# Set-up of a recurrence and expert kernel: small copies to ScalarE, decay tiles to GpSimd, two row statistics moved

**Trace summary.** One profiled execution on the slowest core, in us unless ns is written; L12 is line 12 of the kernel. 1 busy time (PEld: TensorE's weight loads), 2 busy tenths in 40 slices (PEclk: granted clock), 3 DMA queues, 4 the chain that ended last, 5 costly groups with the idle time before them and its releaser, 6 DMA issues.

```text
span 756.4 us, 9770 instructions
## 1 busy us (share of the span) xinstructions
PE 700.0 (93%) x3362; PEld 340.9 (45%) x3362; DVE 499.6 (66%) x840; ACT 389.8 (52%) x632; POOL 94.6 (12%) x109
## 2 busy tenths in 40 slices
PE   3466479999999999999999999999999999999998
PEld 2355364444444444444444444444444444444443
DVE  6999966997855765566557655665576556444443
ACT  5679867835546543654454436544554356433430
POOL 2455480202000200020002000110002000000000
PEclk9557769999999999999999999999999999999999
DMA  9300005201100300030003000200011000000112
GB/s 320 128 1 0 1 1 178 73 1 57 56 0 1 112 0 1 2 111 1 1 1 111 1 1 0 82 31 0 0 55 55 0 0 0 1 0 1 56 69 98
DMA packets 17108, 30.44 MB, mean 40 GB/s; under 512 B 800, under 2 KB 2984, under 8 KB 17072
## 3 DMA queue, kind: packets, MB, share of 16 engines
q1 hardware_dynamic: 16896, 29.89, 11.4%
q10 hardware_dynamic: 176, 0.09, 0.0%
HBM read 25.78 MB, written 4.19 MB: 40 GB/s over the span
## 4 chain that ended last, share of the span: by engine, by line
PE 85%; DVE 7%; ACT 3%; issue 2%; DMA 1%; POOL 0%; SPq 0%; DVEq 0%; POOLq 0%; ACTq 0%
PE ps L1560 15%; PE ps L1559 15%; PE ps L1558 15%; PE ps L1584 11%; PE ps L1588 11%; PE ps L1586 11%; DVE arena_t L912 2%; DMA xa<-in_x_dram 1%; PE ps L1499 1%; PE ps L1500 1%; PE ps L1501 1%; DVE arena_t L922 1%; DVE ps L904 1%; DVE bn L877 1%; DVE xa L929 0%
## 5 line engine op out<-in xcount | busy, mean ns | idle before, releaser
L1558 PE MATMUL ps<-arena_y,arena_v 128*128 128x512 f16 x512 | 194.0, 379 | 0.0
L1559 PE MATMUL ps<-arena_y,arena_v 128*128 128x512 f16 x512 | 194.0, 379 | 0.0
L1560 PE MATMUL ps<-arena_y,arena_v 128*128 128x512 f16 x512 | 194.0, 379 | 0.0
L1297 DVE SCALAR_TENSOR_TENSOR arena_v<-arena_t,scale,arena_v 128x512 f16<-128x512 f32 x112 | 86.3, 770 | 118.1 <-ACT arena_v L818 118.1
L1246 DVE SCALAR_TENSOR_TENSOR xa<-ps,rwd,xa 128x512 f32<-128x512 f32 x128 | 95.7, 748 | 66.5 <-PE ps L1560 66.0
L814 ACT ACTIVATE arena_t<-arena_t,bias,gsc 128x512 f32<-128x512 f32 x84 | 67.9, 808 | 100.5 <-DVE arena_t L1333 53.1
L818 ACT ACTIVATE arena_v<-arena_t,scale 128x512 f16<-128x512 f32 x112 | 80.8, 722 | 5.0
L1558 PEld LDWEIGHTS ps<-arena_y,arena_v 128*128 128x128 f16 x512 | 50.1, 98 | 60.8 <-DVE arena_v L1212 0.3
L1560 PEld LDWEIGHTS ps<-arena_y,arena_v 128*128 128x128 f16 x512 | 50.1, 98 | 60.4
L1559 PEld LDWEIGHTS ps<-arena_y,arena_v 128*128 128x128 f16 x512 | 50.1, 98 | 60.2
L578 POOL TENSOR_TENSOR arena_s<-stage 128x512 f32<-128x512 f32 x7 | 8.9, 1268 | 372.8 <-DMA stage<-in_L_ffn_w_dram 341.4
(11 more groups left out here) (218 smaller groups left out, 1127.5 us busy)
## 6 DMA issues: line engine op xcount, KB each, us to landing
stage<-in_L_ffn_w_dram SPq DMA_DIRECT2D x15, 1024.0 KB, 5.1
arena_v<-in_ctx_dram SPq DMA_DIRECT2D x4, 1024.0 KB, 14.0
out_dram<-xa SPq DMA_DIRECT2D x16, 256.0 KB, 2.0
xa<-in_x_dram SPq DMA_DIRECT2D x3, 1024.0 KB, 11.8
xa<-in_x_dram SPq DMA_DIRECT2D x4, 256.0 KB, 3.8
stage<-in_L_ffn_w_dram SPq DMA_DIRECT2D x4, 256.0 KB, 3.4
b2b<-in_L_ffn_b_dram SPq DMA_DIRECT2D x2, 256.0 KB, 6.4
b1rows<-in_L_ffn_b_dram ACTq DMA_DIRECT2D x1, 64.0 KB
```

The source lines that it names most:

```text
L1297: nc.vector.scalar_tensor_tensor(hl[:, n, f, :], g32[:, slot, :], scale[:, par, HID:HID + 1], hh[:, n, f, :], ALU.mult, ALU.subtract).then ...
L1558: nc.tensor.matmul(psB[t], hid_h, w2h[:, par, f, :], start=(f == 0), stop=False)
L1559: nc.tensor.matmul(psB[t], hid_h, w2l[:, par, f, :], start=False, stop=False)
L1560: last = nc.tensor.matmul(psB[t], hid_l, w2h[:, par, f, :], start=False, stop=(f == FT - 1))
```

**Starting point.**

| | before |
|---|---|
| median of three runs | 758.12 us (757.0 to 759.23) |
| the profiled execution: time, span | 758.23 us, 756.4 us |
| TensorE matmul busy | 700.0 us, 93% of the span |
| VectorE busy | 499.6 us, 66% |
| ScalarE busy | 389.8 us, 52% |
| GpSimd busy | 94.6 us, 12% |
| granted TensorE clock, mean of the span | 0.955 |
| VectorE busy from 20 to 30 us of the span | 9.93 us of 10 |
| VectorE busy from 40 to 50 us | 9.97 us of 10 |
| TensorE matmul busy from 140 to 756 us | 613.04 us of 616 |

**Task.**

```python
def step(carry, kv_t):                       # one token, 512 channels, 8 sequences of 256
    aa, bb, pp = carry
    kt, vt = kv_t
    ww = u + kt                              # u = time_first
    q = jnp.maximum(pp, ww)
    e1 = jnp.exp(pp - q)
    e2 = jnp.exp(ww - q)
    y_t = (e1 * aa + e2 * vt) / (e1 * bb + e2)
    ww2 = pp + w                             # w = -exp(time_decay)
    ...
x = x + wkv(time_decay, time_first, layernorm(x), ctx)
h = layernorm(x)
router_logits = h @ gate_w.T
_, sel = top_k(router_logits.sum(axis=0), 2)
rw = softmax(router_logits[:, sel], axis=1)
g = gelu(einsum('nd,kdf->knf', h, w1[sel]) + b1[sel][:, None, :])
y = einsum('knf,kfd->knd', g, w2[sel]) + b2[sel][:, None, :]
x = x + einsum('nk,knd->nd', rw, y)
```

**Change tried.** The copy of the decay and bonus columns out of PSUM, and the copies of the gate columns and of the first bias, go from VectorE to ScalarE. The four `decay` tiles are made by GpSimd, and the scans of the first four units wait for them. On VectorE the five small operations of the bonus chain now stand between the statistics of tile 1 and of tile 2. ScalarE makes `edec`, `dcol` and the two float16 identities first. The statistics of tiles 8 and 9, which stood in steps 0 and 1, follow behind the numerator of unit 0 in step 1.

```diff
--- before.py
+++ after.py
@@ -240,7 +240,7 @@
         c_rowsT = sem("c_rowsT")
         c_edec = sem("c_edec")
         c_dcol = sem("c_dcol")
-        c_dve = sem("c_dve")
+        c_decay = sem("c_decay")
         c_bonus = sem("c_bonus")
         c_gateT = sem("c_gateT")
         c_g3 = sem("c_g3")
@@ -534,6 +534,10 @@
 
             for t in (1, 3):
                 first_norm(t)
+            pool.wait_ge(c_pool, 5)
+            pool.wait_ge(c_dcol, 1)
+            for j in range(CT):
+                nc.gpsimd.tensor_scalar(decay[:, j, :], mask[:, :], dcol[:, j:j + 1], None, ALU.mult).then_inc(c_decay, 1)
 
             pool.wait_ge(c_g3, 1)
             nc.gpsimd.tensor_copy(g3[:, :, 0, :], gT[:, :, :]).then_inc(c_g3, 1)
@@ -665,19 +669,25 @@
                 nc.scalar.activation(xh[:, :, t * P:(t + 1) * P], psX[t % 2].rearrange("p (k n) -> p k n", k=CT),
                                      ACT.Copy, scale=X_SCALE).then_inc(xh_ready, 1)
 
-            first_rstd(0)
-
+            act.wait_ge(c_rowsT, 1)
+            nc.scalar.activation(cols[:, :], psM[:, 0:2 * CT], ACT.Copy).then_inc(c_cols, 1)
             act.wait_ge(c_cols, 1)
             nc.scalar.activation(edec[:, :], cols[:, 0:CT], ACT.Exp).then_inc(c_edec, 1)
-            first_norm(0)
             act.wait_ge(c_edec, 1)
             nc.scalar.activation(dcol[:, :], edec[:, :], ACT.Exp, scale=-1.0).then_inc(c_dcol, 1)
+            nc.scalar.activation(identh[:, :], ident[:, :], ACT.Copy).then_inc(c_idh, 1)
+            nc.scalar.activation(nidenth[:, :], ident[:, :], ACT.Copy, scale=-1.0).then_inc(c_idh, 1)
+            first_rstd(0)
+            first_norm(0)
             first_norm(2)
+            act.wait_ge(c_gateT, 1)
+            nc.scalar.activation(gT[:, :, :], psM[:, 64:64 + CT * E].rearrange("p (k e) -> p k e", k=CT),
+                                 ACT.Copy).then_inc(c_g3, 1)
+            nc.scalar.activation(b1T[:, :, :].rearrange("p e f -> p (e f)"), psM[:, 128:256],
+                                 ACT.Copy).then_inc(c_ready, 1)
             act.wait_ge(c_bonus, 5)
             nc.scalar.activation(ebonus[:, :], bonus[:, :], ACT.Exp).then_inc(c_bonus, 1)
             first_rstd(1)
-            nc.scalar.activation(identh[:, :], ident[:, :], ACT.Copy).then_inc(c_idh, 1)
-            nc.scalar.activation(nidenth[:, :], ident[:, :], ACT.Copy, scale=-1.0).then_inc(c_idh, 1)
             for s in range(STEPS):
                 if at(s, LAG_HIGH) is not None and not (at(s, LAG_RESIDUAL) is not None
                                                         and at(s, LAG_RESIDUAL) > TILES - 6):
@@ -907,6 +917,8 @@
 
                 j = u % CT
                 dve.wait_ge(v_used, 2 * u + 2)
+                if u < CT:
+                    dve.wait_ge(c_decay, u + 1)
                 product = psV[j % 2].rearrange("p (b n) -> p b n", n=T)
                 for b in range(RB):
                     nc.vector.tensor_tensor_scan(sv[:, j, b * SEG + 1:(b + 1) * SEG],
@@ -944,15 +956,9 @@
                 nc.vector.tensor_reduce(logits[:, t, :], psM[:, 0:3 * E].rearrange("p (s e) -> p e s", s=3), AX_X,
                                         ALU.add).then_inc(lg_done, 1)
 
-            for t in range(GB):
+            for t in range(2):
                 dve.wait_ge(d_x0[t], 16)
                 statistics(t)
-            for t in range(GB):
-                aggregate(t)
-
-            dve.wait_ge(c_rowsT, 1)
-            nc.vector.tensor_copy(cols[:, :], psM[:, 0:2 * CT]).then_inc(c_cols, 1)
-            minus_mean(0)
             dve.wait_ge(c_cols, 1)
             nc.vector.tensor_scalar(bonus[:, :], cols[:, CT:2 * CT], U_MAX, -U_MAX, ALU.min, ALU.max).then_inc(c_bonus, 1)
             dve.wait_ge(c_bonus, 1)
@@ -962,30 +968,26 @@
             dve.wait_ge(c_bonus, 3)
             nc.vector.tensor_scalar(minus_c[:, :], shift[:, :], -1.0, None, ALU.mult).then_inc(c_bonus, 1)
             nc.vector.tensor_tensor(u_minus_c[:, :], bonus[:, :], shift[:, :], ALU.subtract).then_inc(c_bonus, 1)
+            for t in range(2, GB):
+                dve.wait_ge(d_x0[t], 16)
+                statistics(t)
+            for t in range(GB):
+                aggregate(t)
+            minus_mean(0)
 
             dve.wait_ge(d_x[0], 16)
             for t in range(GB, 2 * GB):
                 statistics(t)
             for t in range(GB, 2 * GB):
                 aggregate(t)
-
+            minus_mean(1)
             dve.wait_ge(c_pool, 6 + E)
-            dve.wait_ge(c_dcol, 1)
-            for j in range(CT):
-                if j == 1:
-                    minus_mean(1)
-                nc.vector.tensor_scalar(decay[:, j, :], mask[:, :], dcol[:, j:j + 1], None, ALU.mult).then_inc(c_dve, 1)
-
-            dve.wait_ge(c_gateT, 1)
-            nc.vector.tensor_copy(gT[:, :, :], psM[:, 64:64 + CT * E].rearrange("p (k e) -> p k e", k=CT)).then_inc(c_g3, 1)
-            nc.vector.tensor_copy(b1T[:, :, :].rearrange("p e f -> p (e f)"), psM[:, 128:256]).then_inc(c_ready, 1)
-            dve.wait_ge(c_dve, CT)
 
             for s in range(STEPS):
                 if s >= GB and s % GB == 0 and s // GB + 1 < NG:
                     minus_mean(s // GB + 1)
                 n = s + 2 * GB
-                if n < TILES:
+                if n < TILES and s > 1:
                     dve.wait_ge(d_x[n // GB - 1], 16)
                     statistics(n)
 
@@ -998,12 +1000,18 @@
                     minus_second_mean(t)
                 if u is not None:
                     terms(u)
-                if n < TILES:
+                if n < TILES and s > 1:
                     aggregate(n)
                 if at(s, LAG_LOW) is not None:
                     low(at(s, LAG_LOW))
                 if u is not None:
                     states(u)
+                if s == 1:
+                    dve.wait_ge(d_x[1], 16)
+                    for n in range(2 * GB, 2 * GB + 2):
+                        statistics(n)
+                    for n in range(2 * GB, 2 * GB + 2):
+                        aggregate(n)
                 if at(s, LAG_LOGIT) is not None:
                     logit(at(s, LAG_LOGIT))
 
```

**After the run.** New time over old: 0.9981, so close to no change.

The changed kernel took 756.62 us (median of 22 runs, 755.59 to 757.95) beside 758.11 us for the kernel before (757.0 to 759.41). The ratio is 0.9981, with a 95% interval of 0.9974 to 0.9987, which is 1.0 to 2.0 us less.

A forecast was written before the change was run, and what follows sets the result against it. The prediction took VectorE to bound the kernel from about 14 to 49 us. Unit 0 starting 3.0 us sooner, less 1.5 us given back, nets 1.5 us: 756.6 us, 0.2% less, range 754.6 to 758.8 us.

The forecast's parts named there:

- VectorE bounds the set-up: From about 14 to 49 us VectorE's rows run nearly without a break, so what it wins there should reach the end.
- Unit 0 starts 3.0 us sooner, at 13.9 us: Start of unit 0: values transposed by 13.85 us, keys ready by about 13.3 us, so near 13.9 us, 3.0 us sooner.
- 1.5 us given back for the statistics of tiles 8 and 9: Behind unit 0 VectorE pays 1.41 us for these statistics; with one tiny aggregation more, 1.5 us is given back.
- Net 1.5 us: Whole kernel: 3.0 us won at the start of unit 0, less 1.5 us given back behind it, leaves 1.5 us.
- The bonus chain delays tiles 2 and 3 by 0.7 us: Set-up on VectorE: the 1.7 us chain fills a 1.0 us wait and delays tiles 2 and 3 by about 0.7 us.
- GpSimd needs 0.76 us for a decay tile: Set-up on GpSimd: 0.76 us a tile; first decay at 11.6 us, fourth near 14 us, ahead of scans at 14.8 us.
- The clock makes the spread, not the gain: TensorE's clock rise near 116 us, falling on other work, moves the end by one or two us either way.

**Why the prediction was right, and which of its steps were not.**

**Cause.** The gain of 1.5 us (758.11 to 756.62 us) comes ahead of 24 us: from the start of the statistics of tile 4 to the numerator of unit 1 it takes 13.11 us instead of 14.41 us, 1.30 us less, and 68.45 us instead of 68.46 us from there to unit 15. What moved is the begin of VectorE's pipeline, 4.03 us behind the start of tile 4's statistics instead of 5.33 us. Before, it stood behind two bounds that end almost at once: VectorE's own list, ended by decay tiles and copies at 15.15 us, and the transfer of tiles 8 to 11, for which the statistics of tile 8, ahead of unit 0, waited until 15.49 us.

Work taken off VectorE paid nothing while those statistics stood there. With the decay tiles alone given to GpSimd, VectorE waited 0.93 us for the transfer and the kernel took 758.47 us beside 758.09 us; with the copies and the bonus chain alone it waited 0.71 us and the kernel took 758.26 us beside 758.09 us. With the statistics alone moved behind unit 0, VectorE's list still held unit 0 until 15.03 us; the stretch from tile 4 to unit 1 was 0.42 us shorter, which the run times (758.11 us beside 758.09 us) neither show nor deny. With the statistics moved and the copies taken off it was 0.71 us shorter (757.13 us beside 758.09 us), with the statistics moved and the decay tiles taken off 0.95 us (757.58 us beside 758.35 us), with all of it 1.30 us. The test of the transfer is a kernel with the decay tiles on GpSimd and the statistics left in place, in which tiles 8 and 9 are loaded by a transfer of their own: the stretch was 1.26 us shorter and the kernel took 757.15 us beside 758.35 us. So the wait for the transfer is shown to be what kept the lighter list from paying.

**VectorE bounds the set-up: half right.** The prediction took the start of tile 8's statistics at 15.49 us as the place that VectorE had reached. The timeline of before hid the other bound: the row has "[0.34 <-issue]", not a DMA, and the chain of waits has "3.65 10.41 DMA xa<-in_x_dram", which puts the transfer's end at 14.06 us; but with the decay tiles alone moved VectorE came there 0.8 us sooner, counted from the statistics of tile 4, and was held until 15.83 us by "DMA xa". The prediction had no such wait. This is the step that failed, and the total did not suffer from it only because the change moved those statistics as well. The prediction booked that move as a pure cost; the runs show it as the part without which the rest measured as nothing.

**Unit 0 starts 3.0 us sooner, at 13.9 us: 2.67 us, at 14.23 us.** The term was a little large. The prediction let the transposes of the values release the first state and had the keys ready by 13.3 us. The values were ready near 14.04 us (12.93 + 1.11 us), and the first state waited 0.28 us for ScalarE's keys, which ran from 13.43 to 14.10 us. Ahead of them in ScalarE's list stands the inverse deviation of tiles 4 to 7 (12.98 to 13.51 us), which needs statistics that could not start before their transfer landed at 10.18 us. The prediction had left this path out; it cost little, since the values came at almost the same time.

**1.5 us given back for the statistics of tiles 8 and 9: 1.39 us.** The statistics of tiles 8 and 9 now stand between units 0 and 1. From the numerator of unit 0 to that of unit 1 it takes 5.85 us instead of 4.46 us; the lead falls from 2.65 us at the first to 1.26 us at the second.

**Net 1.5 us: 1.30 us by the rows of the start.** The measured medians differ by 1.49 us, with 1.0 to 2.0 us by the interval, so the remaining 0.2 us is not clear of the spread. That the median met the forecast of 756.6 us to 0.02 us is luck: the two terms were too large by 0.33 and 0.11 us, which in part cancel.

**The bonus chain delays tiles 2 and 3 by 0.7 us: it did not.** These five small operations, now between the statistics of tiles 1 and 2, ran from 4.89 to 5.70 us, 0.8 us instead of the 1.7 us of before, and VectorE still waited 0.36 us for tile 2. It won nothing either: with the copies and the chain alone the kernel took 758.26 us beside 758.09 us, and VectorE waited 1.66 us for tiles 4 to 7.

**GpSimd needs 0.76 us for a decay tile: 1.58 us.** The prediction took the time of a tile of 512 columns. The term was off by a factor of two and cost nothing. The first tile was done near 11.7 us, ahead of the scans at 15.16 us, the fourth at 16.38 us, long before unit 3.

**The clock makes the spread, not the gain: the second half holds, the first in part.** Over 20 to 50 us the granted clock was 0.51 before and 0.99 after, which looks like a cause. It is none: with tiles 8 and 9 loaded apart it was 0.50 and the kernel was faster, with the decay tiles alone or the statistics alone moved it was 1.00 and the kernel was not, and the stretch from unit 1 to unit 15 took 68.44 to 68.47 us in all eight kernels, at either level. The kernel before shows it too: of 33 runs, the 22 with a mean granted clock of 0.950 to 0.959 had a median of 758.1 us, the 11 with 0.971 to 0.977 one of 758.3 us. Where TensorE is waited for, from unit 15 to ScalarE's Gelu table load, it took 24.57 to 26.17 us in eight executions, ordered not by kernel but by the granted clock of that stretch: 0.72 and 0.71 for 24.57 and 25.09 us, 0.69 for 25.46 to 25.79 us, 0.68 for 25.97 to 26.17 us. That is 1.6 us of spread. The first transfers, which landed up to 0.9 us apart, add to it. In the chain of waits of before a matmul of that stretch takes 0.43 us, and 0.23 us once the clock is at its upper level (2.4 instead of 1.2 GHz):

```profile
115.56 0.43 PE ps L1465
115.99 0.28 PE ps L1466
116.27 0.23 PE ps L1467
```

In the profiled execution after, the rise came one matmul earlier in the work (0.37 and 0.22 us where 0.43 and 0.28 us stand above, 0.12 us less), and four transposes some 10 us ahead of it took 0.53 instead of 0.77 us, 0.24 us less: together that is the step of the lead from 1.27 us at unit 15 to 1.60 us at the table load, and no work of the change lies in it.

**What to carry to other kernels.**

Where an engine works its list in order, ask of the instruction that ends the set-up not only when the engine reached it but when its input had landed: here two bounds that ended 0.34 us apart looked like one, and each part that moved only one of them measured as nothing. So such parts are to be tried together, or the input brought in a smaller transfer ahead: with the decay tiles on GpSimd, tiles 8 and 9 loaded apart gave 1.26 of the 1.30 us without a change of VectorE's order. To find 1 us in 758 us, compare a piece of the timeline that begins at the same transfer in both kernels: work that the change did not touch, from unit 1 to unit 15, repeated to 0.03 us in eight kernels, where the ratio of the medians had an interval of 1 us. A piece that ends at another transfer repeats less well (5.10 and 5.42 us in two kernels that waited for the same one).

**What the runs showed of the hardware that was not expected.**

GpSimd's multiplication of a 128 x 514 tile by a column took 1.57 to 1.58 us, while its multiply and add on 128 x 512 took 0.77 us, in the same kernel and one after the other. Two columns more and one operation less took twice the time. What does it (the length, the layout of the tile, the form of the instruction) was not tried. The Trainium skill, page GPSIMD Engine Reference, § 3.1 Elementwise — side-by-side cycle accounting, states about 1.8 cycles an element as the best case and 768 ns for 512 elements; the trace agrees for the tiles of 512 columns, and the tiles of 514 lie at twice that.

One GpSimd cast of 128 x 32 took 1.22 us in the changed kernel, and 0.21 us when it came again. It started with VectorE's scan over `decay` and the exponentials of the keys `s1`, both in SBUF, and ended with it:

```profile
16.32 1.22 POOL L543 CAST g<-gT 128x32 bf16<-128x32 f32 x1
...
16.34 1.20 DVE L928 TENSOR_TENSOR_SCAN arena_t<-decay,arena_t 128x514 f32<-128x514 f32 x1
```

Both ended at 17.54 us. The Trainium skill, page SBUF — State Buffer, § Who interferes with whom, says that a VectorE instruction with two SBUF inputs contends with a GpSimd instruction that reads SBUF; these two rows agree. It cost nothing here, since the router needs that tile much later.

The other direction shows on VectorE. Its small `nmr` instruction (128 x 4, both inputs in SBUF) took 0.16 us where GpSimd stood idle and 0.39 us in the changed kernel, 0.45 us with the decay tiles alone on GpSimd, while a decay tile ran there. Two operations of the bonus chain took 0.55 and 0.59 us beside GpSimd's normalisations before, and 0.16 and 0.15 us after, where they stand ahead of them.
